# A 32-sequence attention block: DRAM layout of the modulation, query and output weights in pieces of 256 columns

### What is the reference?

```python
# x [32, 128, 1024], cond [32, 1024], all float32; 16 heads of 64, 4 key/value heads, latent 256
proj = t_emb @ W_ada.T + b_ada                  # W_ada [2048, 1024]
scale, shift = proj[:, :C], proj[:, C:]
h = (x - mu) * rsqrt(var + LN_EPS)
h = h * (1.0 + scale[:, None, :]) + shift[:, None, :]
q = h @ Wq.T                                    # Wq [1024, 1024]
c_kv = h @ Wkd.T                                # Wkd [256, 1024]
k, v = c_kv @ Wku.T, c_kv @ Wvu.T               # each [256, 256]
# rotary embedding of q and k
attn = softmax(q @ k_exp.T / 8)                 # per head
out = x + (attn @ v_exp) @ Wo.T                 # Wo [1024, 1024]
```

### Which lines change?

Three weights are rearranged on the host. Before, each was one array of partition x k-tile x all columns, and a load took 256 columns of it: eight runs of 1 KB for each partition. After, the piece is the first index, and a load takes partition x k-tile x 256 columns as they lie: one run of 8 KB for each partition. The tiles in the core, the order of the loads, their bytes and their waits are the same.

```diff
-                sp.dma_start(ada_slot[n % len(ada_slot)], w_ada_t[:, :, n * WC:(n + 1) * WC]).then_inc(
+                sp.dma_start(ada_slot[n % len(ada_slot)], w_ada_t[n]).then_inc(
                     ada_loaded[n % len(ada_slot)], 16)
...
             for pieces, src in ((W_Q, wq_t), (W_O, wo_t)):
-                sources |= {w: src[:, :, c * WC:(c + 1) * WC] for c, w in enumerate(pieces)}
+                sources |= {w: src[c] for c, w in enumerate(pieces)}
...
+def _column_pieces(w_t):
+
+    k, n = w_t.shape
+    return np.ascontiguousarray(w_t.reshape(k // P, P, n // WC, WC).transpose(2, 1, 0, 3))
...
-        "w_ada_t": _k_tiles(a["w_ada"].T),
+        "w_ada_t": _column_pieces(a["w_ada"].T),
-        "wq_t": _k_tiles(a["wq"].T[:, order]),
+        "wq_t": _column_pieces(a["wq"].T[:, order]),
-        "wo_t": _k_tiles(a["wo"].T[order]),
+        "wo_t": _column_pieces(a["wo"].T[order]),
```

### Where does the old version spend its time?

One profiled execution on the slowest core, in us unless ns is written; L12 is line 12 of the kernel. 1 busy time (PEld: TensorE's weight loads), 2 busy tenths in 40 slices (PEclk: granted clock), 3 DMA queues, 4 the chain that ended last, 5 costly groups with the idle time before them and its releaser, 6 DMA issues.

```text
span 1166.9 us, 19570 instructions
## 1 busy us (share of the span) xinstructions
PE 1127.1 (97%) x6256; PEld 956.6 (82%) x6256; DVE 680.7 (58%) x1330; ACT 644.2 (55%) x2034; POOL 396.9 (34%) x300
## 2 busy tenths in 40 slices
PE   5679999999999999999999999998999999999998
PEld 2578888888888888888888888887988888888887
DVE  1468777877787778777877787779422222122121
ACT  1368788878887888788878887876311001001000
POOL 1344454545454545454545454535000000000000
PEclk9989999999999999999999999999999999999999
DMA  9935222241224222322231223122244443443442
GB/s 286 268 100 149 100 61 76 58 96 64 74 58 97 60 76 58 90 68 76 58 89 68 76 58 92 47 91 73 95 158 162 162 153 117 162 146 124 162 144 90
DMA packets 54680, 123.84 MB, mean 106 GB/s; under 512 B 9216, under 2 KB 29824, under 8 KB 54528
## 3 DMA queue, kind: packets, MB, share of 16 engines
q1 hardware_dynamic: 53936, 123.39, 34.7%
q10 hardware_dynamic: 720, 0.14, 0.1%
HBM read 89.92 MB, written 33.59 MB: 106 GB/s over the span
## 4 chain that ended last, share of the span: by engine, by line
PE 77%; ACT 10%; DVE 5%; DMA 4%; issue 3%; ACTq 0%; SPq 0%; POOL 0%; DVEq 0%
PE bank L593 21%; PE bank L546 12%; PE bank L545 12%; PE bank L544 12%; PE bank L552 7%; PE bank L565 7%; ACT probs L896 5%; ACT h L843 2%; ACT y_corr L818 2%; PE bank L649 2%; PE bank L650 2%; DMA probs<-w_ada_t 1%; DVE pt_lo L1031 1%; DVE yt L1169 1%; DMA yt<-w_ada_t 1%
## 5 line engine op out<-in xcount | busy, mean ns | idle before, releaser
L544 PE MATMUL bank<-w_hi,h_hi 128*128 128x512 f32 (+1 forms) x576 | 215.1, 373 | 5.4 <-DVE w_lo L1031 5.4
L546 PE MATMUL bank<-w_hi,h_lo 128*128 128x512 f32 (+1 forms) x576 | 217.0, 377 | 0.0
L545 PE MATMUL bank<-w_lo,h_hi 128*128 128x512 f32 (+1 forms) x576 | 216.0, 375 | 0.0
L489 POOL TENSOR_TENSOR probs<-probs,rsum 128x512 f32<-128x512 f32 x128 | 135.3, 1058 | 200.5 <-DVE rsum L1159 200.5
L593 PE MATMUL bank<-w_hi,h_hi 128*128 128x512 f32 x496 | 200.1, 403 | 0.0
L593 PE MATMUL bank<-w_hi,h_lo 128*128 128x512 f32 x496 | 195.4, 394 | 0.0
L593 PE MATMUL bank<-w_lo,h_hi 128*128 128x512 f32 x496 | 194.3, 392 | 0.0
L896 ACT ACTIVATE probs<-bank,negmax 128x128 f32<-128x128 f32 x512 | 181.0, 372 | 8.1 <-DVE negmax L1153 5.8
L818 ACT ACTIVATE h_hi<-h 128x512 fp32r<-128x512 f32 (+1 forms) x80 | 57.4, 718 | 136.4 <-PE bank L546 88.8
L544 PEld LDWEIGHTS bank<-w_hi,h_hi 128*128 128x128 f32 x576 | 109.4, 190 | 26.7 <-DVE w_lo L1031 6.0
L479 POOL TENSOR_TENSOR xt<-xt,stat 128x1024 f32<-128x1024 f32 x32 | 78.6, 2456 | 147.7 <-DMA xt<-x_t 112.0
(11 more groups left out here) (96 smaller groups left out, 2196.3 us busy)
## 6 DMA issues: line engine op xcount, KB each, us to landing
xin<-x_in SPq DMA_DIRECT2D x48, 512.0 KB, 3.3
xt<-x_t SPq DMA_DIRECT2D x32, 512.0 KB, 6.2
y_dram<-yt SPq DMA_DIRECT2D x32, 512.0 KB, 6.8
out<-probs SPq DMA_DIRECT2D x32, 512.0 KB, 3.0
h<-y_dram SPq DMA_DIRECT2D x16, 512.0 KB, 4.7
xt<-y_dram SPq DMA_DIRECT2D x16, 512.0 KB, 5.1
xt<-x_in SPq DMA_DIRECT2D x16, 512.0 KB, 4.4
stat<-stat_dram SPq DMA_DIRECT2D x32, 128.0 KB, 5.3
```

The lines of the kernel that those rows point to most:

```text
L489: pool.tensor_tensor(probs[:, u], probs[:, u], rsum[:, u, :].unsqueeze(2).to_broadcast([P, G, P]), ALU.mult).then_inc(p_ready, 1)
L544: pe.matmul(acc, a_hi, b_hi, start=(n == 0), stop=False)
L545: pe.matmul(acc, a_hi, b_lo, start=False, stop=False)
L546: last = pe.matmul(acc, a_lo, b_hi, start=False, stop=(n == len(pairs) - 1))
```

### How long did it take before?

| | |
|---|---|
| time, median of 3 runs | 1169.2 us (1169.08 to 1171.99) |
| span of the profiled execution (its own time was not recorded) | 1166.9 us |
| TensorE (PE) busy | 1127.1 us, 97% |
| VectorE / ScalarE / GpSimd busy | 680.7 / 644.2 / 396.9 us |
| packets of the main DMA queue | 53936, 123.39 MB, 34.7% of 16 engines' span |
| DMA packets under 512 B / under 2 KB / under 8 KB / all | 9216 / 29824 / 54528 / 54680 |

### What was expected?

TensorE, busy 97% of the span, was taken as the bound, loads counting only in the first 65 us. 0.8+0.3+1.0 = 2.1 us, less a little for waits on statistics, gave 1.9 us: 1167.3 us, within 1163.5 to 1170.2.

### Did it help?

New time over old: 0.9963, so close to no change.

The kernel takes 1165.49 us (median of 6 runs, 1164.76 to 1168.01) against 1169.76 us (6 runs, 1169.08 to 1171.99): a ratio of 0.9963, 95% interval 0.9951 to 0.9976, or 4.3 us less. The profiled execution took 1164.76 us and has a span of 1163.0 us, 3.9 us less than before.

A forecast was written before the change was run, and what follows sets the result against it.

The forecast's parts named there:

- Where the change acts: First 65 us, where TensorE waits for loads: four changed loads lie on the chain of waits, 34.8 us in all.
- The term of the start: First three loaded slices: brought to 385 GB/s they give 2.1 us; small constant tables share them, so half counted, 1.0 us.
- The term of the plateau: Three modulation loads, 26 us on the chain, with transfer engines already full: can gain some 3%, about 0.8 us.
- The term of the query piece: Load of the query weight at 50 us: faster transfer in long runs gains 0.3 us.
- The way to the other side: Long runs hold engines longer; 1 KB statistics store and loads behind come about 2 us later; 1171 us; slower 0.04.

### Why the prediction came out in direction and at under half the size

**The main cause.** The first modulation load landed in 5.13 us instead of 8.08, so that TensorE's first projection began at 6.46 us instead of 9.42, and the later loads went at 420 GB/s instead of 384 between 10 and 20 us. Together the modulation was finished 4.36 us sooner, and the kernel took 4.3 us less. Two runs hold this up. With only the modulation weight in the new layout the kernel took 1165.84 us, within the noise the same as with all three weights (1165.49). With only the first of its eight pieces in 8 KB runs it took 1166.80 us against 1169.87, 3.1 us of the gain.

The forecast was 1.9 us less. The measured time lies within its stated range of 1163.5 to 1170.2 us, but the outcome that it held likeliest, within 0.3% of the time before, did not come: the kernel is 0.37% faster, which it gave a chance of 0.27. The place was right, the sizes were not.

**Where the change acts: right.** The forecast was that TensorE is the limit all through and the loads count only in the first 65 us. The steady part between 100 and 800 us kept its 695 us of TensorE work.

**The term of the start: mis-sized, and this is the step that missed most.** The forecast found that the first three slices of 1.9 us moved too little (177, 217, 327 GB/s) and that 2.1 us could be had there, then gave half of it to the small rotary tables loaded at the same time, and counted 1.0 us. It came to 2.96 us, or to 2.26 in the profile of the kernel with the modulation weight alone rearranged, whose first load is the same. With the tables taken out of the start and the 1 KB runs kept, the first projection still began at 9.22 us and the kernel took 1169.73 us against 1169.26: by these traces the tables cost 0.2 us there, not the 1.0 us counted for them. The slow start belongs to the loads in short runs. The bytes in the slices were also the wrong measure. After the change they moved 259, 383 and 424 GB/s, by the forecast's own sum 1.7 us' worth more, and yet the load landed 2.97 us sooner (6.32 instead of 9.29). A load has landed when its last run has, and the engines had meanwhile gone on with the loads behind it: by then the queue's finished packets came to 1.75 MB (of 1024 KB) before the change and to 1.32 MB after it.

**The term of the plateau: mis-sized.** The forecast gave 3%, 0.8 us, because loads of 4 KB runs elsewhere in the kernel stayed at 418 GB/s or less and because a load with 8 KB runs, the down-projection weight, needed 11.2 us in the same traffic. The first reason allowed more than 3%: 418 is 8% above the 387 GB/s of the plateau. The stretch from 10 to 20 us went from 384 to 420 GB/s, 9%; the two other kernels with all modulation runs of 8 KB moved 397 and 411 there, 3% and 7% more. The seven later loads gave 1.40 us (1.06 with the modulation weight alone rearranged), and over half of that, 0.79 us, came after the pause that ends at 24 us and not in the plateau. The comparison with the one load misled: in every kernel it is the same, and it landed in 9.2 to 12.9 us, in 11.3 with the modulation loads ahead of it in long runs and in 9.7 with all of them but the first in short ones. Time from issue to landing in a full queue says little of a load's own layout.

The cost of a run can be read off the packets: 46 ns at the median for 1 KB, 84 for 2 KB and 309 for 8 KB, which is some 8.4 ns for each run and some 37.6 ns for each KB. The Trainium skill, DMA: Bandwidth & Descriptors, section "Why small descriptors are slow (HBM only)", has a fixed overhead of about three cycles for each packet beside a cycle for 32 bytes; an estimate by it is 35 cycles for 1 KB and 259 for 8 KB, 7.5% less per byte. The trace agrees in kind and shows twice that, 39.0 against 46.4 ns per KB, 16% less. The same page, section "Specifications", names 512 B as the smallest transfer for line rate; by that rule 1 KB runs would be at it already and the change would have given nothing, but the plateau rose from 384 to 420 GB/s here, and the measurement decides.

**The term of the query piece: too small to be told.** 0.3 us were counted for it. The load at 50 us did become shorter, from 8.71 to 7.71 us, yet with the old layout for the query and output weights the kernel took 1165.84 us instead of 1165.49, a difference within the noise. No run shows whether the 0.3 us reach the end.

**The way to the other side: did not come at its size.** It was that the 1 KB statistics store would stand longer behind long runs, by about 2 us. From the first store's issue to the load that waits for it took 24.02 - 16.09 = 7.93 us before and 20.45 - 12.79 = 7.66 us after. The second store, on the chain, took 3.62 us instead of 3.15; that is why 3.88 us of the 4.36 are left at the query load. Long runs are not shown to be the reason: with only the first modulation piece in them the same store took 3.69 us.

**What stays open.** Why a part of the short runs is slow as loads set in. It is no fixed cost of a run: between 3 and 6 us most runs took the 46 ns of later, and 118 of the 628 took over one and a half times that. Runs of 2 KB at the old place began just as slowly (first projection at 9.32 us, 63 ns per KB between 3 and 6 us, as with 1 KB), and that kernel's gain can't be told from none (ratio 0.9992, 0.9980 to 1.0005). Nor does it belong to the kernel's first microseconds: in the kernel before, 156 of 604 runs were slow between 24 and 28 us and 119 of 642 between 52 and 56 us, each time after a pause in which SyncE had issued no loads. The place has a part: 1 KB runs with each piece in one contiguous megabyte began at 7.96 us and gave 1.9 us of the 4.3, with the plateau still at 385 GB/s. It is not the place alone either: 8 KB runs 64 KB apart began at 6.86 us and gave the whole gain (1165.02 us). What the memory or the engines do at those times no run here shows.

### What carries over to other kernels?

Where a kernel's start is a chain of loads through a few slots, lay each load out so that a partition reads one long run (8 KB here; 2 KB gave no gain that can be told); how the partitions lie to each other matters little then (1165.02 us with the runs 64 KB apart, 1165.49 us in one block). Expect the most from the first load, since nothing can hide it, and settle a doubt about what shares its time by moving that other traffic. Do not judge a load's layout by its landing time in a full queue, which was 9.2 to 12.9 us for one unchanged load; look at the times of its packets, their mean beside their median.

### What did the runs show of the hardware?

A core's transfer engines moved 407 to 441 GB/s in most slices of the plateau with 8 KB runs, against 381 to 393 with 1 KB runs whose busy share was full as well (1.08): a full share does not mean that no more bytes can pass. The Trainium skill, DMA: Bandwidth & Descriptors, section "Where 436 GB/s comes from", puts the ceiling of the ports at 435 GB/s; the stretch from 10 to 20 us stays below it at 420 GB/s, while single slices of 1.9 us read up to 441.

Short runs cost more as loads set in than in the steady plateau, at the kernel's start and after each pause: in the kernel before, 64.1 ns per KB between 3 and 6 us, 71.0 between 24 and 28 and 90.4 between 52 and 56, against 46.4 between 10 and 20 us. The median stays at 46 ns in all four stretches; what raises the mean is a part of the runs, 118 of 628, 156 of 604 and 119 of 642, that took over one and a half times the median, against 10 of 3234 in the plateau. Doubling the run to 2 KB at the old place left the early figure at 63. Runs of 8 KB took 39.5 ns per KB between 3 and 6 us and 39.0 between 10 and 20, but they are not spared everywhere: 12 of the 13 that began before 3 us were slow (median 729 ns instead of 309), and 18 of 78 between 22 and 26 us.
